# One attention step, its two score pairs side by side and one fixed piece of other work behind them; q and k turned whole and split afterwards; the choice of the shift made in the head

## The edit

q and k are turned whole: PE transposes 2 blocks of `qk_cos` and the shift, ACT copies them to `qkT`, DVE masks the high part (`d_high`) and POOL subtracts (`d_low`) in turned form, three tile steps after the tile's first stage in the head, and one unit later in attention. A store is four DMAs and one for the shift. In attention both pairs of scores stand side by side, then one fixed piece of a tile's other work, then `values`; a first-FFN tile takes 8 steps, from the first of a unit to its last, FFNs 17 to 27 mostly 6. `a_up` writes to the free half of ps2 in batch 0's units. The choice of batch 0 lies inside the quantisation of tile 8's hidden values, whose transposes move into attention. SP's order for batch 1 is spread out, with a semaphore of its own for the last tile.

```diff
+STORES = 5 * 16
-        def d_high(v, f, s):
-            v.wait_ge(qk_ready, f + 1)
...
+        def d_high(v, f):
+            r = f % RING
+            v.wait_ge(qkT_ready, 2 * f + 2)
+            v.tensor_scalar(partsT[:, r, 0, :, :].bitcast(U32), qkT[:, r, :, :].bitcast(U32), HIGH_BITS, None,
                             ALU.bitwise_and).then_inc(high_ready, 1)
+        def d_low(g, f):
+            r = f % RING
+            g.wait_ge(high_ready, f + 1)
+            g.tensor_tensor(partsT[:, r, 1, :, :], qkT[:, r, :, :], partsT[:, r, 0, :, :], ALU.subtract).then_inc(low_ready, 1)
...
         def d_store(sp, b, t, i):
-            sp.wait_ge(partsT_ready, 2 * i + 2)
-            sp.dma_start(parts_dram[b, :, cols].rearrange("(k p) n -> p k n", p=P),
-                         partsT[:, i % RING, :, :]).then_inc(parts_stored[i % RING], 16)
...
+            sp.wait_ge(low_ready, i + 1)
+            for qk in range(2):
+                for k in range(2):
+                    dst = parts_dram[b, qk * H * PR:(qk + 1) * H * PR, cols]
+                    dst = dst.rearrange("(h k d) n -> k h d n", k=2, d=DH)[k]
+                    sp.dma_start(dst, partsT[:, r, k, qk, :]).then_inc(parts_stored[r], 16)
...
-        START = {9: 0, 10: 14, 11: 28, 12: 42, 13: 56, 14: 70, 15: 86, 16: 102, 17: 118,
-                 18: 132, 19: 145, 20: 158, 21: 171, 22: 196, 23: 206, 24: 216, 25: 226, 26: 236, 27: 246}
+        START = {17: 65, 18: 71, 19: 77, 20: 83, 21: 89, 22: 96, 23: 102, 24: 108, 25: 114, 26: 119, 27: 124}
...
+            def last_of_head():
+                d_rope(v, 0, NT - 1, NT - 1, 1, ps[3][:, 1, :])
+                d_high(v, NT - 3)
+                d_norms(v, NT - 1, NT - 1, 1)
+                largest_norm(0)
+                choose(0, misc[:, 1, :])
+            b_products(v, NT, 0, ps[0][:, 0, :], ps[0][:, 1, :])
+            c_apply(v, NT, NT - 1, 1)
+            ab_quantise(v, NT, 0, NT + 1, 1, between=last_of_head)
+            d_high(v, NT - 2)
+            d_high(v, NT - 1)
...
+            for t in range(QT, NT - 1):
+                stored(t)
+            for g in range(3):
+                load(g, QT, NT - 1)
+            load(3, 0, QT)
+            store(NT - 1)
+            stored(NT - 1)
+            load_operands(sp, 1, slice(0, GJ), slice((NT - 1) * P, L), last_loaded)
+            load(3, QT, NT - 1)
...
+            def beside_first(u, st):
+                p = FIRST + u
+                c, s = p - 1, (p - 1) % 2
+                if st == 1:
+                    b_transpose(pe, c, s, b0)
+                    if u:
+                        turn(u - 1)
+                if st == 2:
+                    b_down(pe, c, s, b1)
+                    a_transpose(pe, p, p % 2, b0)
+                if st == 3:
+                    a_gate(pe, p, p % 2, b0)
+                if st == 4:
+                    c_transpose(pe, c, s, b1)
+                    a_up(pe, p, p % 2, ps[2][:, (u - 1) % 2, :])
+                if st == 5:
+                    c_project(pe, c, s, b1)
...
                     for pr in range(2):
                         scores(u, st, pr)
-                        beside(2 * step + pr)
+                    if u < UNITS:
+                        beside_first(u, st)
+                    else:
+                        beside_second(step)
```

376 lines of the change are left out of this document (195 added, 181 removed).

## What the kernel has to compute

```python
def fp4_quant_dequant(x):                 # blocks of 16 along the last dim
    scale = maximum(max(abs(xb)) / 6.0, 1e-12)
    return _GRID[searchsorted(_MID, abs(xb / scale))] * sign(xb) * scale
def ffn(x):
    gate, y = fp4_linear(x, w_gate), fp4_linear(x, w_up)      # 352 wide
    return fp4_linear(silu(gate) * y, w_down)
def attn(x):
    q, k, v = x @ W_q.T, x @ W_k.T, x @ W_v.T                 # 16 heads x 8
    q, k = _apply_rope(q, sin, cos), _apply_rope(k, sin, cos)
    weights = softmax(einsum('blhd,bshd->bhls', q, k) / sqrt(8), axis=-1)
    return einsum('bhls,bshd->blhd', weights, v).reshape(B, L, 128) @ W_o.T
x = x + 0.5 * ffn(layernorm(x)); x = x + attn(layernorm(x)); x = x + 0.5 * ffn(layernorm(x))
```

## Baseline

| | |
|---|---|
| median of 3 runs (lowest, highest) | 511.75 us (511.64, 512.41) |
| the profiled execution: time; its span | 508.93 us; 507.1 us |
| busy: PE; DVE; ACT; POOL | 411.8; 298.3; 286.9; 72.5 us |
| chain that ended last, by engine | PE 58%, DVE 20%, ACT 12%, issue 6%, POOL 4% |
| mean granted TensorE clock | 0.894 |
| DMA packets | 23190, 16.78 MB |

### One profiled run, no edit

The page is one execution under the profiler, slowest core; times in us unless marked ns, Lnnn a source line. Parts: engine busy times, 40 slices in busy tenths (PEclk is TensorE's granted clock), DMA queues, the critical chain, the costliest instruction groups (busy, mean ns, idle before and its releaser), DMA issues.

```text
span 507.1 us, 6733 instructions
## 1 busy us (share of the span) xinstructions
PE 411.8 (81%) x2237; PEld 166.1 (33%) x2237; DVE 298.3 (59%) x1016; ACT 286.9 (57%) x390; POOL 72.5 (14%) x167
## 2 busy tenths in 40 slices
PE   0456856469998999989897999999999999999563
PEld 0223533333333333332322332333333333333332
DVE  5899999737547657623562525625515562554695
ACT  1121222238777778754874678677897665676111
POOL 4023242211202202211110011000100101000200
PEclk9997588659999999966995999999999997899776
DMA  5001333330000000000002960000000010000000
GB/s 177 5 1 31 97 87 103 95 103 8 16 23 18 5 23 22 1 21 2 21 0 55 145 140 28 0 1 1 1 1 0 2 43 6 1 5 6 5 6 16
DMA packets 23190, 16.78 MB, mean 33 GB/s; under 512 B 2399, under 2 KB 21663, under 8 KB 23151
## 3 DMA queue, kind: packets, MB, share of 16 engines
q1 hardware_dynamic: 22579, 15.95, 12.7%
q10 hardware_dynamic: 576, 0.39, 0.3%
HBM read 10.76 MB, written 5.57 MB: 32 GB/s over the span
## 4 chain that ended last, share of the span: by engine, by line
PE 58%; DVE 20%; ACT 12%; issue 6%; POOL 4%; DMA 1%; DVEq 0%; ACTq 0%; POOLq 0%
PE ps L1042 20%; PE ps L1028 15%; ACT prob L911 10%; PE ps L339 4%; PE ps L298 4%; PE ps L295 4%; PE ps L374 2%; PE ps L1050 2%; PE ps L328 2%; POOL rstd L283 1%; DVE bscale L228 1%; DVE hT L212 1%; PE ps L492 1%; DVE th L233 1%; DVE th L241 1%
## 5 line engine op out<-in xcount | busy, mean ns | idle before, releaser
L911 ACT ACTIVATE prob<-ps 128x1024 f32<-128x1024 f32 x256 | 249.5, 1025 | 102.7 <-PE ps L1028 102.6
L1042 PE MATMUL ps<-prob,Vop 128*32 128x512 f32 x1024 | 144.0, 636 | 0.1
L1028 PE MATMUL ps<-Qop,Kop 34*128 34x512 f32 x512 | 117.2, 495 | 10.4 <-ACT prob L911 7.4
L1028 PEld LDWEIGHTS ps<-Qop,Kop 34*128 34x128 f32 x512 | 46.4, 192 | 132.1 <-ACT prob L911 87.0
L281 POOL TENSOR_TENSOR rstd<-moments,eps 128x1 f32<-128x1 f32 x48 | 9.2, 191 | 247.9 <-DVE moments L500 147.1
L339 PE MATMUL ps<-wdT,hT 128*128 128x128 f32 (+1 forms) x192 | 33.0, 314 | 11.6 <-DVE moments L500 4.1
L295 PE MATMUL ps<-wguT,xT 128*128 128x352 f32 x64 | 33.0, 603 | 4.0 <-ACT xT L212 3.8
L762 DVE COPY Osb<-ps 128x512 f32<-128x512 f32 x16 | 11.0, 687 | 41.3 <-PE ps L1042 41.3
L212 DVE COPY hT<-ps 128x256 f32<-128x256 f32 (+1 forms) x36 | 11.1, 350 | 38.8 <-PE ps L328 38.8
L339 PEld LDWEIGHTS ps<-wdT,hT 128*128 128x128 f32 (+1 forms) x192 | 26.9, 212 | 21.0 <-issue 7.6
L1042 PEld LDWEIGHTS ps<-prob,Vop 128*32 128x32 f32 x1024 | 20.5, 110 | 40.0 <-issue 30.2
(11 more groups left out here) (96 smaller groups left out, 477.0 us busy)
## 6 DMA issues: line engine op xcount, KB each, us to landing
parts_dram<-partsT SPq DMA_DIRECT2D x16, 256.0 KB, 2.3
Kop<-parts_dram SPq DMA_DIRECT2D x32, 64.0 KB
Qop<-parts_dram SPq DMA_DIRECT2D x32, 64.0 KB
Kop<-parts_dram SPq DMA_DIRECT2D x16, 128.0 KB
X<-x SPq DMA_DIRECT2D x2, 512.0 KB, 5.6
Qop<-parts_dram SPq DMA_DIRECT2D x32, 32.0 KB
Qop<-parts_dram SPq DMA_DIRECT2D x8, 128.0 KB
out<-X SPq DMA_DIRECT2D x1, 512.0 KB, 2.7
```

The source lines that it names most:

```text
L911: a.activation(prob[:, step % SLOTS, 2 * pr:2 * pr + 2, :], ps[pr][:, :, :], ACT.Exp, scale=SM_SCALE).then_inc(probs_ready, 1)
L1028: last = pe.matmul(ps[pr][:, q, :], Kop[r0:r0 + KS, gj, st * P:(st + 1) * P], Qop[r0:r0 + KS, gj, half * QC:(half + 1) * QC], start=True, ...
L1042: last = pe.matmul(ps[2][32 * j:32 * j + 32, u % 2, :], Vop[u % 2][:, st, j, :], prob[:, step % SLOTS, j, :], start=(st == 0), stop=(st == ...
```

## Expected

Attention was taken as bound by PE, with clock falls after waits on top. Terms +5.7 + 2.2 - 4.5 - 20.9 - 6 + 4 = -19.5 us on the profiled 508.9 gave 489.4, as median 492, range 486 to 498.

## Measured

New time over old: 0.9669, so faster.

| | before | changed |
|---|---|---|
| median (lowest to highest) | 511.69 us (510.46 to 512.41, 4 runs) | 494.46 us (491.54 to 498.02, 4 runs) |
| profiled execution; span | 508.93; 507.1 us | 491.54; 489.4 us |
| busy: PE; DVE; ACT; POOL | 411.8; 298.3; 286.9; 72.5 us | 396.5; 292.0; 282.1; 73.1 us |
| mean granted clock; DMA packets | 0.894; 23190 | 0.888; 26732 |

The ratio is 0.9669, 95% interval [0.96, 0.9737]: 17 us faster. PE is busy for 15.3 us less, at a mean clock that is no higher. From the page of the changed kernel, the chain that ended last: SP's queue, absent before, now has 13% of it, and of the 22.8 us that PE stands idle ahead of score matmuls, 14.4 end with a DMA.

The account below looks back on a forecast made before the run.

Parts of the forecast that it names:

- SP per tile; of it the landing wait: SP's queue in the head: three more issues at 0.45 us raise a tile from 7.2 to 8.6 us; landing 1.56.
- before unit 1: Head and unit 0: SP's late tiles undo the earlier attention start; unit 1's first exp 5.7 us later.
- unit 1: Attention unit 1: 19.4 us plus 4 us of cold clock, against 21.2 before: +2.2 us.
- units 2 to 4: Attention units 2 to 4: 58.2 us against 62.7, at 19.4 a unit: -4.5 us.
- units 5 to 7: Units 5 to 7 with W_o work: 60.0 us against 80.9, without clock falls: -20.9; bounds -21 and -8.
- units 8 to 15: Second-half attention: 167 us against 173.0, with a 3 us wait and a fall at step 71: -6; bounds -15, +4.
- tail: After the last step: `a_up` of FFN 27 moves to the very last step, its hidden values come later: +4 us.
- rival 4: Score pairs in attention: the second waits for its exp, so adjacent pairs cost 0.86 us, not 0.66: 502 us; chance 0.11.
- The price of a fall: PE's clock falling to 1.2 GHz after a wait in attention: 6.5 us each from the windows, 6 used.
- The first: SP's queue in the head: every store DMA pays its whole way to memory, 52 us more, 544 us; chance 0.05.
- The second rival: Step 71's wait does not occur or lower the clock, and unit 0's fall is short: 483 us; chance 0.22.
- the third: Fixed pieces in attention steps wait for DVE, POOL and ACT: one or two more falls, 500 to 508 us; chance 0.2.

Follow-up runs that it names:

- experiment 2: The changed kernel, but the choice of batch 0 behind the whole quantisation, as before the change: 492.3 us, ratio 0.9752.
- experiment 3: The changed kernel, but each tile's high and low part in the head one tile step earlier: 484.23 us, ratio 0.9583.
- experiment 4: The changed kernel, but SP stores and loads batch 1's last tile ahead of three group loads needed later: 483.62 us, ratio 0.9566.
- experiment 1: The changed kernel, but the piece of other work again between a step's two score pairs: 504.57 us, ratio 0.99.
- experiment 12: The changed kernel with earlier high and low parts and batch 1's last tile ahead of group loads, but batch 1's choice behind the quantising: 484.06 us.
- experiment 5: The kernel before, with batch 1's choice inside the quantising and the transpose behind the copy of the parts one half-step later: 500.6 us, ratio 0.9703.
- 11: The kernel before, with only batch 1's choice moved inside the quantising; the transpose behind the copy of the parts stays: 502.0 us, ratio 0.9937.
- experiment 10: Changed kernel with earlier high/low parts, batch 1's last tile ahead of group loads, the head's last two stores back to back, FFN 19 at step 78: 469.26 us.
- experiment 6: The changed kernel with high and low parts one tile step earlier and batch 1's last tile ahead of groups 2 and 3: 476.74 us, ratio 0.9345.
- experiment 8: The changed kernel with one more DMA per store, the shift written in two halves of 8 heads, same bytes: 493.64 us, ratio 0.9656.

## Afterwards

### Why the prediction was right, and where not

The forecast was 492 us with 486 to 498 as its own range; it came out at 494.46. The sum was -19.5 us, the spans differ by -17.7. That the two are so near is in part luck: terms missed by up to 4.0 us, in both directions. Term by term:

| term | predicted | measured |
|---|---|---|
| first scores | 101.7 | 101.52 |
| SP per tile; of it the landing wait | 8.6; 1.56 | 9.0; 1.04 |
| waits of steps 6 and 7 | 2.5 and 6.7 | 3.9 and 5.9 |
| before unit 1 | +5.7 | +8.2 |
| unit 1 | +2.2 | -1.8 |
| units 2 to 4 | -4.5 | -4.5 |
| units 5 to 7 | -20.9 | -22.0 |
| units 8 to 15 | -6 | -2.7 |
| tail | +4 | +5.1 |

**The mechanisms were those named, in the main.** SP's queue takes back what the earlier start of attention gives (experiment 2: a start 2.9 us later brings unit 1 only 0.4 later; experiment 3: SP's stores earlier bring it 8.3 sooner), the last tile of batch 1 is late for step 71 (experiment 4), units 5 to 7 keep their clock.

**Before unit 1, +2.5 us beyond the forecast: the price of a store issue.** The prediction took 0.45 us for each further issue. A 64 KB store out of `partsT` cost SP (2.47 + 0.04) / 4 = 0.63 us and the one for the shift 0.59, where the earlier trace rows had one store of four blocks at 0.41 and a shift at 0.50. The new stores each take every second group of 8 rows in DRAM; whether that is the reason, no run shows. The same queue issued the loads at 0.31 to 0.43. Part of it was made good by a shorter landing wait. From the first store at 58.81 us (forecast 59.5) SP came to the last one at 122.30 (120.3), and tile 7's loads were issued by 131.36 (128.9): those 2.5 us are the term's error.

**Unit 1, 4 us less.** The step that failed is "19.4 and 4 us of cold clock". The clock did fall in unit 0's waits, but it was up again when unit 1 began. The three windows are step 6 with the wait of step 7, step 7 itself as far as unit 1's first exp, and for comparison the fall at step 71:

```profile
124.34:133.28 8.94, 3.08 (x12) 0.70 (x12) 0.79 (x3) 1.94 (x2) 0.00 (x0) 0.50 0.32 83
133.28:137.68 4.40, 4.40 (x19) 1.41 (x19) 0.00 (x0) 2.33 (x5) 0.00 (x0) 0.56 0.01 4
294.20:304.40 10.20, 9.29 (x38) 3.85 (x38) 1.62 (x5) 3.88 (x4) 0.45 (x1) 0.50 0.14 43
```

Granted is 0.50 and 0.56, half speed (1.2 GHz) almost up to the first exp of unit 1, and 1.00 (2.4 GHz) over all of unit 1. So no cold clock was left to pay there, and step 7 itself paid for it (PE busy for all of 4.40 us). Step 7's own half speed is in the forecast's 3.7 us already; the 4 us for unit 1 counted a second one that did not come. At step 71 half speed lasted 10.2 us.

**Units 2 to 7.** Units 2 to 4 took 58.2 us, the forecast to the tenth. The price of 0.20 us for a split step is right where PE bounds the step, but in steps that wait for exps splitting gains as much (experiment 1), so the pairs' being adjacent gives 0.15 us a unit here. Of the 1.5 us by which such a unit became shorter, 0.55 is work that stands elsewhere now, as said under the result, and 0.17 the two transposes that a tile saves (0.64 us for `d_transpose` in PE's timeline of before, 0.47 after). The remaining 0.6 goes with the new places of the pieces: PE's idle time fell by 0.4 us a unit, of which `b_down` had only 0.1. No run takes that apart further.

In units 5 to 7 "no fall" held in ten of the eleven profiled kernels of the changed order, and in the eleventh it came with the wait that experiment 12 puts at their end. So without waits of a microsecond the clock stayed. The prediction's reading of the earlier trace rows, a fall for each wait, is too strong all the same: it left out the 1.50 us wait at 247.13, behind which the clock stayed, and experiments 5 and 11 show further such cases and one fall behind 0.58 and 0.55 us. What taking the two waits out of the old order is worth by itself stays open: the four executions of experiment 5 lie 5.6 to 16.1 us below the 508.93 of before. Two small slips: its 60.0 us for units 5 to 7 are 0.5 more than its own 58.2 and 1.3 (58.92 were measured), and rival 4 takes off 6 us of pushed exps where the sums hold about 5.

**Units 8 to 15, 3.3 us more than forecast.** With 170.3 us they lie outside the 158 to 167 that the prediction named as a sign. Step 71 is not the reason: its wait was 4.6 us and not 3 (the last store began 10.1 us into the unit instead of 8.7, and its issues took 3.1 us instead of 2.3), but its fall cost 4.0 and not 6, so the two took 8.6 where 9 were forecast. The term that was sized too small is the 4 us for the late turn and FFNs 25 and 26, without a fall. The turn with its fall took 2.3 us (unit 10, 22.46 against 20.13 in experiment 10), two waits for `hq` 1.0 each, and the fall behind the first of them 1.6 (unit 14, 21.98 against 20.41 in experiment 6): 5.9. The other 1.8 us are not traced.

The price of a fall, 6 us in the forecast, came out between 2 and 6 besides the wait: 2.4 in experiment 12 (4.4 less 1.98), 4.0 at step 71, 5.6 for unit 5 in experiment 5 (7.1 less 1.50). **The tail** is 1.1 us longer than forecast; the wait of 3.33 us for FFN 27's hidden values is the one that was foreseen, the rest is not traced.

**The rivals.** The first, every store paying its whole way, was refuted by the landing wait of 1.04 us behind five issues and by experiment 8. The Trainium skill ("DMA: Bandwidth & Descriptors", Rules for kernel authors) advises to coalesce small transfers. In this kernel four 64 KB stores for one of 256 KB cost 2.1 us of SP's time per tile, of issue and not of transfer; the tile grew by 1.8 us, and all of that was paid, because SP's queue was the bound there. The second rival, a clock that stays up, was not so; the third, late pieces, was so in small (steps 82, 119 and 124). The fourth was right only behind steps without a piece.

The Trainium skill ("TensorE: Matmul & The Clock Gate", What's actually happening) lists half speed as the state of an idle engine. Read as strictly as in the prediction, that would have spared experiment 12; its row disagrees, with 0.51 granted over the 6.88 us behind 1.98 us of wait, while PE was busy throughout.

### What to carry to other kernels

Where an edit splits a DMA, count its issues on the queue that carries them, and ask first whether that queue has idle time later: here SP had none, and 1.8 us per tile undid a start of attention 5 us earlier. What an engine gains ahead of a wait on another queue is worth nothing until that queue is made shorter or begins sooner; a reordering of it, one step earlier or one tile ahead, gave 15.7 us with no instruction less. And in an order written by hand look at each short wait, and at what stands on the other engine just ahead of the instruction that ends it: moved by one step, it was worth 2 to 5 us here, and made another such wait. Since a fall of the clock does not follow each wait, one profiled execution does not show what an edit did to the clock.
